# Cross-attention: probabilities rounded on ScalarE, outputs moved on VectorE, maxima negated after the transpose

### What does this kernel compute?

```python
scores = jnp.einsum('bhqd,bhkd->bhqk', q, k) / np.sqrt(HEAD_DIM).astype(np.float32)
attn = jax.nn.softmax(scores.astype(jnp.float32), axis=-1).astype(q.dtype)
out = jnp.einsum('bhqk,bhkd->bhqd', attn, v)
```

### What does the change do?

ScalarE makes the rounded part of the probabilities right after the exponential. VectorE copies the outputs from PSUM (`take_o`) between the two maxima of a group. The context subtraction moves behind the second maxima of its group. The raw maxima are transposed, and VectorE negates and splits them as it reads them back from PSUM.

```diff
@@ -614,8 +613,8 @@
 
                 def max_turn(s, b, h, bank):
 
-                    pe.wait_ge(neg_ready, 2 * b + h + 1)
-                    pe.transpose(bank[0:32, 0:Q], neg_max[:, h, :], ident[0:Q, 0:Q]).then_inc(t_mm, 1)
+                    pe.wait_ge(a_max, 16 * b + 8 * h + 8)
+                    pe.transpose(bank[0:16, 0:Q], row_max[:, h, :], ident[0:Q, 0:Q]).then_inc(t_mm, 1)
 
                 def v_part(s, n, par, job, part):
 
@@ -720,33 +719,29 @@
                     dve.tensor_reduce(row_max[:, g // 4, (g % 4) * 4 + 2 * p:(g % 4) * 4 + 2 * p + 2],
                                       row_banks(s, p)[0:Q, 0:2, 0:K], AX, ALU.max).then_inc(a_max, 1)
 
-                def negate(s, b, h):
-
-                    dve.wait_ge(a_max, 16 * b + 8 * h + 8)
-                    if s is None or s > 0:
-                        dve.wait_ge(t_mm, 2 * b + h - 1)
-                    dve.tensor_scalar(neg_max[:, h, 0:16].bitcast(F32R), row_max[:, h, :], -1.0, None, ALU.mult).then_inc(neg_step, 1)
-                    dve.wait_ge(neg_step, 2 * b + h + 1)
-                    dve.scalar_tensor_tensor(out=neg_max[:, h, 16:32], in0=row_max[:, h, :], scalar=-1.0,
-                                             in1=neg_max[:, h, 0:16], op0=ALU.mult, op1=ALU.subtract).then_inc(neg_ready, 1)
-
                 def take_turned(s, b, h, bank):
+
                     dve.wait_ge(t_mm, 2 * b + h + 1)
                     if s is None or s > 0:
                         dve.wait_ge(shift_in[h], NSD * b)
-                    dve.tensor_copy(max_t[h][:], bank[0:32, 0:Q]).then_inc(t_ready, 1)
-
-                def split_p(s, b, g):
-                    dve.wait_ge(exp_ready, NG * b + g + 1)
-                    if s is None or s > 0 or g >= 2:
-                        dve.wait_ge(pv_mm, NG * b + g - 1)
-                    dve.tensor_copy(p_hi[g % 2][:], p_f[g % 2][:]).then_inc(p_hi_ready, 1)
-                    if s == B - 1:
-                        dve.wait_ge(p_hi_ready, NG * b + g + 1)
-                        if g == 0:
-                            dve.wait_ge(p_lo_ready, NG * b)
-                        dve.tensor_tensor(p_lo[g % 2][:, 0:2, :], p_f[g % 2][:, 0:2, :], f(p_hi[g % 2][:, 0:2, :]),
-                                          ALU.subtract).then_inc(p_lo_ready, 1)
+                    dve.tensor_scalar(shift_hi[h][:], bank[0:16, 0:Q], -1.0, None, ALU.mult).then_inc(t_hi_ready, 1)
+                    dve.wait_ge(t_hi_ready, 2 * b + h + 1)
+                    dve.scalar_tensor_tensor(out=shift_lo[h][:], in0=bank[0:16, 0:Q], scalar=-1.0,
+                                             in1=f(shift_hi[h][:]), op0=ALU.mult, op1=ALU.subtract).then_inc(t_ready, 1)
+
+                def take_o(s, b, g):
+                    dve.wait_ge(pv_mm, NG * b + g + 1)
+                    if s is None or s > 0 or g >= OB:
+                        dve.wait_ge(o_out[g % OB], 16 * (NG // OB * b + g // OB))
+                    dve.tensor_copy(o_sb[g % OB][:], o_ps[0:VW, 0:REP * Q]).then_inc(o_ready, 1)
+
+                def last_p_lo(b, g):
+
+                    dve.wait_ge(p_hi_ready, NG * b + g + 1)
+                    if g == 0:
+                        dve.wait_ge(p_lo_ready, NG * b)
+                    dve.tensor_tensor(p_lo[g % 2][:, 0:2, :], p_f[g % 2][:, 0:2, :], f(p_hi[g % 2][:, 0:2, :]),
+                                      ALU.subtract).then_inc(p_lo_ready, 1)
 
                 def split_v(s, n, par, job):
                     b = v_batch(s, n)
@@ -768,45 +763,45 @@
                     dve.tensor_tensor(c_lo[par][:, cs, :], c_raw[:, cs, :], f(c_hi[par][:, cs, :]), ALU.subtract).then_inc(c_lo_ready, 1)
 
                 def emit(s, n, par, j):
+                    ahead = lambda k: None if s is None else s + k
                     for g in range(NG):
                         if g == 0 and s == -1:
                             split_k(n + 1, k_bank(1 - par, 1), 1)
-                        if g == 2:
-                            for q, k in lo_splits(s, g):
-                                split_ctx(n + k, (par + k) % 2, q)
                         if on(s, 1):
-                            row_maxima(None if s is None else s + 1, n + 1, g, 0)
+                            row_maxima(ahead(1), n + 1, g, 0)
                         if g == 0 and on(s, 1) and s != -1:
                             split_k(n + 1, k_bank(1 - par, 1), 1)
                         if g == 1 and on(s, 0):
                             take_turned(s, n, 1, ring[1 - par])
                         if g == 6 and on(s, 1):
-                            take_turned(None if s is None else s + 1, n + 1, 0, ring[par])
+                            take_turned(ahead(1), n + 1, 0, ring[par])
                         if s == B - 2 and g >= NG - DEN_PARTS:
                             i = g - (NG - DEN_PARTS)
                             part = den[:, i * NDEN // DEN_PARTS:(i + 1) * NDEN // DEN_PARTS]
                             dve.wait_ge(den_in, 16)
                             dve.reciprocal(part, part).then_inc(den_rec, 1)
+                        if g >= 2 and on(s, 0):
+                            take_o(s, n, g - 2)
+                        if g < 2 and on(s, -1):
+                            take_o(ahead(-1), n - 1, NG - 2 + g)
                         if g == 5:
                             split_v(s, n, par, 1)
-                        for q, k in lo_splits(s, g) if g != 2 else []:
-                            split_ctx(n + k, (par + k) % 2, q)
-                        if on(s, 0):
-                            split_p(s, n, g)
+                        if s == B - 1:
+                            last_p_lo(n, g)
                         if on(s, 1):
-                            row_maxima(None if s is None else s + 1, n + 1, g, 1)
-                            if g == 3:
-                                negate(None if s is None else s + 1, n + 1, 0)
-                            if g == 7:
-                                negate(None if s is None else s + 1, n + 1, 1)
+                            row_maxima(ahead(1), n + 1, g, 1)
                         if g == 1:
                             split_v(s, n, par, 0)
                         if g == 3 and on(s, 2):
                             split_k(n + 2, k_bank(par, 0), 0)
                         if g == 6:
                             split_v(s, n, par, 2)
+                        for q, k in lo_splits(s, g):
+                            split_ctx(n + k, (par + k) % 2, q)
 
                 schedule(dve, emit)
+                take_o(B - 1, B - 1, NG - 2)
+                take_o(B - 1, B - 1, NG - 1)
 
             @block.gpsimd
             def _(pool):
@@ -835,11 +830,12 @@
                         act.wait_ge(p_lo_rest, g - 1)
                     act.activation(p_f[g % 2][:], b_ps[0:KCS, :, 0:REP * Q], ACT.Exp, scale=SCALE).then_inc(exp_ready, 1)
 
-                def take_o(s, b, g):
-                    act.wait_ge(pv_mm, NG * b + g + 1)
-                    if s is None or s > 0 or g >= OB:
-                        act.wait_ge(o_out[g % OB], 16 * (NG // OB * b + g // OB))
-                    act.copy(o_sb[g % OB][:], o_ps[0:VW, 0:REP * Q]).then_inc(o_ready, 1)
+                def round_p(s, b, g):
+
+                    act.wait_ge(exp_ready, NG * b + g + 1)
+                    if s is None or s > 0 or g >= 2:
+                        act.wait_ge(pv_mm, NG * b + g - 1)
+                    act.copy(p_hi[g % 2][:], p_f[g % 2][:]).then_inc(p_hi_ready, 1)
 
                 def take_v(s, n, par, job):
                     b = v_batch(s, n)
@@ -868,10 +864,7 @@
                     for g in range(NG):
                         if on(s, 0):
                             exponentials(s, n, g)
-                        if g >= 2 and on(s, 0):
-                            take_o(s, n, g - 2)
-                        if g < 2 and on(s, -1):
-                            take_o(ahead(-1), n - 1, NG - 2 + g)
+                            round_p(s, n, g)
                         if g in (1, 4, 6):
                             take_v(s, n, par, (1, 4, 6).index(g))
                         if g in (3, 7) and on(s, 2):
@@ -880,8 +873,6 @@
                             split_ctx(ahead(k), n + k, (par + k) % 2, q)
 
                 schedule(act, emit)
-                take_o(B - 1, B - 1, NG - 2)
-                take_o(B - 1, B - 1, NG - 1)
 
 
 def phase_output(nc, x, wf_t, bias, gate_t, in_scale, out_scale, o_scr, r_scr, out, ident, wo_raw, spare,
```

More of the change, by code:

```diff
@@ L387, in phase_attention @@
         row_max = sb("a_row_max", [Q, 2, 16])
-        neg_max = sb("a_neg_max", [Q, 2, 32])
-        max_t = [sb(f"a_max_t{i}", [32, Q], F32R) for i in range(2)]
+        shift_hi = [sb(f"a_shift_hi{i}", [16, Q], F32R) for i in range(2)]
+        shift_lo = [sb(f"a_shift_lo{i}", [16, Q], F32R) for i in range(2)]
         a_ps = ps("a_ps", [P, 2, 512])
@@ L406, in phase_attention @@
         a_max = sem("a_a_max")
```

(7 more changed lines are left out.)

### Where does the old version spend its time?

The page is one execution under the profiler, slowest core; times in us unless marked ns, Lnnn a source line. Parts: engine busy times, 40 slices in busy tenths (PEclk is TensorE's granted clock), DMA queues, the critical chain, the costliest instruction groups (busy, mean ns, idle before and its releaser), DMA issues. The chain is left out here.

```text
span 1249.0 us, 18761 instructions
## 1 busy us (share of the span) xinstructions
PE 1135.2 (91%) x6232; PEld 972.9 (78%) x6232; DVE 810.0 (65%) x1081; ACT 457.1 (37%) x610; POOL 556.9 (45%) x259
## 2 busy tenths in 40 slices
PE   3999998889999999999999999998659999999996
PEld 2999997778887788788887888886447888888874
DVE  6554421677878887788778877878755555555542
ACT  5221110144534454444444454445532222222220
POOL 5111001056665555656665665566432435344331
PEclk9999998799999999999999999999788999999998
DMA  7556434544345444544454444334793433424100
GB/s 236 165 130 173 109 91 134 156 123 127 98 123 146 123 102 116 148 119 106 131 138 120 105 134 128 91 90 160 176 266 93 141 110 115 136 84 140 44 35 34
DMA packets 156929, 156.06 MB, mean 125 GB/s; under 512 B 86560, under 2 KB 142112, under 8 KB 154832
## 3 DMA queue, kind: packets, MB, share of 16 engines
q1 hardware_dynamic: 152816, 140.75, 41.7%
q0 software_dynamic: 4064, 14.68, 3.5%
HBM read 99.03 MB, written 37.39 MB: 109 GB/s over the span
## 5 line engine op out<-in xcount | busy, mean ns | idle before, releaser
L720 DVE TENSOR_REDUCE a_row_max<-a_ps 112x2 f32<-112x750 f32 x248 | 232.2, 936 | 118.9 <-PE a_ps L584 117.4
L824 POOL TENSOR_TENSOR p_buf<-a_p_f,p_buf 125x1344 fp32r<-125x1344 f32 x60 | 184.9, 3081 | 183.8 <-DVE p_buf L743 183.8
L836 ACT ACTIVATE a_p_f<-b_ps 125x1344 f32<-125x1344 f32 x128 | 165.6, 1294 | 204.7 <-PE b_ps L597 201.0
L824 POOL TENSOR_TENSOR a_p_lo<-a_p_f,p_buf 125x1344 fp32r<-125x1344 f32 x60 | 184.9, 3082 | 96.8 <-DVE p_buf L743 96.8
L584 PE MATMUL a_ps<-a_k_st,a_q_st 96*112 96x376 f32 x496 | 134.0, 352 | 40.6 <-DVE a_row_max L720 39.6
L611 PE MATMUL o_ps<-p_buf,a_v_st 125*66 125x448 f32 x384 | 142.3, 370 | 4.5 <-POOL p_buf L820 2.6
L584 PEld LDWEIGHTS a_ps<-a_k_st,a_q_st 96*112 96x112 f32 x496 | 79.4, 178 | 64.5 <-DVE a_row_max L720 57.6
L743 DVE CAST p_buf<-a_p_f 125x1344 fp32r<-125x1344 f32 x128 | 114.7, 896 | 10.4 <-PE o_ps L612 10.0
L1068 PE MATMUL o_w_ps<-o_wo_hi,o_a_hi 128*128 128x512 f32 x224 | 92.4, 412 | 14.5 <-DVE o_a_lo L1357 8.0
L597 PE MATMUL b_ps<-a_q_st,a_k_st 98*125 98x448 f32 x384 | 104.1, 380 | 0.2 <-ACT a_p_f L836 0.2
L1140 PE MATMUL o_f_ps<-o_sign,o_xs_hi 128*128 128x512 f32 x224 | 93.2, 416 | 3.2 <-DVE o_xs_lo L1293 3.2
(11 more groups left out here) (165 smaller groups left out, 2711.3 us busy)
## 6 DMA issues: line engine op xcount, KB each, us to landing
spare<-in_ctx_t SPq DMA_DIRECT2D x16, 1504.0 KB, 6.8
a_q_st<-q_scratch SPq DMA_DIRECT2D x96, 224.0 KB, 3.7
o_scratch<-a_o_sb SPq DMA_DIRECT2D x128, 115.5 KB
q_scratch<-p_buf SPq DMA_DIRECT2D x256, 56.0 KB, 1.7
a_k_st<-a_k_hi SPq DMA_DIRECT2D x256, 47.0 KB, 2.3
spare<-o_scratch SPq DMA_DIRECT2D x84, 128.0 KB, 3.3
q_x_in<-in_x POOLq DMA_DIRECT2D x16, 448.0 KB, 4.4
spare<-r_scratch SPq DMA_DIRECT2D x56, 128.0 KB, 3.5
```

Source lines behind the costliest of these rows:

```text
L720: dve.tensor_reduce(row_max[:, g // 4, (g % 4) * 4 + 2 * p:(g % 4) * 4 + 2 * p + 2], row_banks(s, p)[0:Q, 0:2, 0:K], AX, ALU.max).then_inc ...
L824: pool.tensor_tensor(p_lo[g % 2][:], p_f[g % 2][:], f(p_hi[g % 2][:]), ALU.subtract).then_inc(p_lo_ready, 1)
L836: act.activation(p_f[g % 2][:], b_ps[0:KCS, :, 0:REP * Q], ACT.Exp, scale=SCALE).then_inc(exp_ready, 1)
```

### How fast was the old version?

| what | value |
|---|---|
| time, median of 3 runs | 1250.51 us (1250.48 to 1253.34) |
| span of the profiled execution | 1249.0 us |
| TensorE busy, 330 to 450 us / 450 to 570 us / 570 to 690 us | 112.49 / 112.61 / 112.38 of 120 us, granted clock 0.99 |
| VectorE busy, same stretches | 94.98 / 95.61 / 95.40 us |
| ScalarE busy | 55.84 / 56.22 / 56.09 us |
| GpSimd busy | 73.05 / 71.69 / 71.35 us |
| context subtraction on VectorE (L768), the four that follow one another from 533.85 us | 0.93, 0.93, 1.38, 2.86 us |
| context rounding on ScalarE (L864), 128x752 | 0.82 us |
| key rest on VectorE from PSUM (L762), 128x376 | 0.54 us |
| turned maxima copied from PSUM (L737) | 0.25 us |
| last slot, rounding on VectorE (L743) from 866.58 and 869.17 us | 1.54 and 1.80 us |

### Faster or slower?

Run time went down by 2.3%.

The changed kernel takes 1221.15 us (median of 4 runs, 1219.56 to 1225.71) against 1250.49 us before: a ratio of 0.9766, 95% interval 0.9745 to 0.9787. The profiled execution is the slowest of the four (1225.71 us, span 1224.0 us). Two executions further down, one of an experiment's kernel (1841.09 us) and one of the kernel before (1592.23 us), ran in a slower state, and the ratios leave them out.

The account below looks back on a forecast made before the run. The prediction took TensorE to set the pace in the attention, idling almost only for row maxima. From 1250.5 us it took 10 us over 13 slots and nothing for the last slot, giving about 1241 us, range 1225 to 1256 us.

Parts of the forecast that it names:

- 1.75 us in all: Attention, TensorE waits per slot after the change: about 0.2, 1.05 and 0.5 us, in place of 2.5 us.
- 3.8 us into a group: Attention group after the change: GpSimd starts about here, right behind ScalarE's rounding, and works until about 6.9 us.
- 3.5 to 5.3 us: Attention group length; ScalarE's added rounding of about 1.25 us beside an exponential of 1.29 us was to stay below it.
- 2.5 us per slot: Attention before the change: TensorE's wait for row maxima in each slot of some 40.3 us, 20.0 us in 326 us.
- all the change can win there, some 35 us: Attention phase: TensorE's waits for the row maxima, about 2.5 us per slot, taken as the most to be won.
- the sum had 10: 13 attention slots: waits of 1.75 us in place of 2.5 us per slot win 10 us.
- nothing in sum: Last slot: ScalarE's 2.6 us per group against 2.5 us, and 2 us back from the lost negation, cancel out.
- 2 us for this: Last slot: the negation taken off VectorE gives back 2 us.
- 2.6 us per group: Last slot after the change: what ScalarE needs per group, where a group took 2.5 us before.
- The rival of 1270 us: Attention: four blocked subtractions cost TensorE 1 us each, 4 us per slot instead of 2.5, 20 us more; slower given 0.19.

### Why was the prediction wrong?

**Direction and cause held, the size did not.** The forecast was 1241 us, 9 us faster, with a range of 1225 to 1256 us; measured were 1221.15 us, 29.3 us faster. The main cause of the outcome is that TensorE waits less for row maxima which stand on VectorE behind GpSimd's long subtraction: the weight load's waits for them fell from 41.9 to 23.2 us over 292 to 760 us. A smaller part is that its clock no longer falls after the longest of these waits. How much hangs on GpSimd's instruction in all is shown by the kernel before with that instruction cut to 32 of 448 columns and VectorE's list of work left as it was: it took 1193.08 us beside 1252.26 us.

**What the forecast had right.** It said that VectorE stands still while GpSimd works, and that after the change all four context subtractions per slot would do so. They do: 2.77, 2.83, 1.74 and 1.70 us, where the kernel before has 0.93, 0.93, 1.38 and 2.86. This agrees with the Trainium skill, "SBUF — State Buffer", section "Who interferes with whom": a VectorE instruction with two SBUF inputs contends with a GpSimd instruction that reads SBUF, and a reduction on this chip never does. The maxima, read from PSUM, keep 0.92 to 0.94 us beside GpSimd in every kernel here. TensorE's waits after the change were foreseen at 0.2, 1.05 and 0.5 us per slot, 1.75 us in all; the weight load's rows show 0.28, 0.85 and 0.79, 1.9 us in all. On the way there two readings were off. GpSimd was put at 3.8 us into a group and began at 2.7 to 3.0 us, so two of the four subtractions stood for 0.8 us only. And a group of the kernel before was put at 3.5 to 5.3 us, where its groups take 4.1 to 9.1 us; ScalarE has room in them all the same.

**The failed step: what the waits of the kernel before cost.** The prediction put them at 2.5 us per slot, "all the change can win there, some 35 us", and set its 1.75 us against them. The 2.5 us came from the matmul's wait rows. Those leave out what overlaps: the weight load waits first. Here is the one long wait of a slot before, and the short one ahead of it:

```profile
502.46 0.27 PEld L584 LDWEIGHTS a_ps<-a_k_st,a_q_st 96*112 96x112 f32 x2 [1.03 <-DVE a_row_max L720]
502.46 0.60 PE L584 MATMUL a_ps<-a_k_st,a_q_st 96*112 96x376 f32 x2 [0.66 <-DVE a_row_max L720]
...
511.15 0.27 PEld L584 LDWEIGHTS a_ps<-a_k_st,a_q_st 96*112 96x112 f32 x2 [2.31 <-DVE a_row_max L720]
511.15 0.60 PE L584 MATMUL a_ps<-a_k_st,a_q_st 96*112 96x376 f32 x2 [2.00 <-DVE a_row_max L720]
```

Measured against a slot in which nothing waits (37.26 us, GpSimd cut down), a slot before lost 3.65 us and a slot after loses 2.00 us. So the difference was 1.65 us per slot and not 0.75, which gives 21.5 us over slots 1 to 13 where the sum had 10. The term that was mis-sized is the 2.5 us: waits followed at full length were set against a view's shorter ones. Besides, the sum stopped at 13 slots: slot 0, which it left out, gave 3.1 us.

**What was missing in the sum: the clock.** In 4 of the 13 slots TensorE's granted clock fell after the 2.0 us wait. Windows of the kernel before behind that wait, in a slot with a fall and in the next slot without one (busy PE, PEld, DVE, ACT, POOL; granted clock; DMA):

```profile
469.00:472.00 3.00, 3.00 (x10) 2.99 (x11) 1.48 (x2) 0.00 (x0) 2.38 (x1) 0.50 0.63 146
511.00:514.00 3.00, 2.85 (x16) 2.75 (x17) 1.72 (x3) 0.22 (x1) 2.06 (x1) 1.00 0.66 139
```

0.50 is 1.2 GHz, 1.00 is 2.4 GHz. The Trainium skill, "TensorE: Matmul & The Clock Gate", section "Part 1: The HAM clock gate", states these two levels and that the gate follows how busy TensorE has been. These rows agree on the levels, and the fall came behind a wait, though not behind each such wait. The exponentials of groups 2 and 3 are 7.52 us apart without a fall and 9.06 with one, so a fall costs 1.5 us, four of them 6 us of the 21.5. The changed kernel has none. What looked like a busy engine in that stretch, PE 3.00 of 3.00 us, was an engine at half its speed.

**Which parts brought it.** Taken out of the changed kernel, the swap (rounding on ScalarE, output copy on VectorE) gives back 26 to 28 us (1248.94), the turning (raw maxima transposed, negated from PSUM) 16 to 18 us (1238.85), and the late place of the context subtraction nothing (1220.51 with the early place). Put alone into the kernel before, the swap wins about 13 us (1239.11) and the turning about 2 us (1249.77), 15 us in sum where both together win 29. The parts need each other. The turning takes the small waits away and leaves the 2.0 us one, after which the clock fell in 12 of 13 slots instead of 4, at 1.5 us each, which ate its gain. The swap shortens the 2.0 us wait to 1.4 us, and none of slots 1 to 13 then has a fall. The trace shows how: rounding on ScalarE doesn't queue behind VectorE's work. If the weight load's earlier waits in the slot are taken off, GpSimd's instruction of group 1 begins 7.5 to 7.7 us into the slot where VectorE rounds (the kernel before, and with the turning alone) and 7.0 to 7.1 us where ScalarE does (with the swap alone, and changed with the early subtraction). That is 0.4 to 0.7 us earlier, and the long wait loses 0.6 us.

**The last slot: "nothing in sum".** It and the change of phase gave 5.2 us. About 3.0 us of it are the slot's first two groups, whose exponentials begin 4.95 and 3.15 us apart before and 2.55 and 2.54 us after; with the negation put back into the changed kernel they are 5.57 and 3.51 us apart. The forecast had 2 us for this, and set against it 2.6 us per group after the change where it took 2.5 us before, 0.8 us in eight groups, so even its own figures left 1.2 us. But the last groups before took 2.84 us, bound by VectorE, which makes another 0.9 us in sum: a rounding that stood behind GpSimd and a rest of the probabilities, one after the other. The other 1.3 us lie between the last exponential and the output phase, and their cause was not looked into.

```profile
869.17 1.80 DVE L743 CAST p_buf<-a_p_f 125x1344 fp32r<-125x1344 f32 x1
871.00 1.09 DVE L748 TENSOR_TENSOR a_p_lo<-a_p_f,p_buf 125x896 fp32r<-125x896 f32 x1
```

After the change ScalarE sets the pace, and it doesn't stand behind GpSimd: 2.54 us per group, as its rows in the last slot after show.

```profile
848.18 1.29 ACT L831 ACTIVATE a_p_f<-b_ps 125x1344 f32<-125x1344 f32 x1
849.50 1.32 ACT L838 CAST p_buf<-a_p_f 125x1344 fp32r<-125x1344 f32 x1
850.72 1.29 ACT L831 ACTIVATE a_p_f<-b_ps 125x1344 f32<-125x1344 f32 x1
```

**The rival of 1270 us** supposed that each of the four blocked subtractions costs TensorE 1 us, 4 us of waiting per slot. All that a slot loses after the change is 2.00 us: VectorE stands mostly where TensorE has other work to do.

**What stays open.** The same wait of 2.0 us was followed by a fall in 4 of 13 slots of the kernel before, in 8 of 13 with the rounding restored on VectorE, and in 12 of 13 with the turning alone, in one trace of each. Why so often in one and so seldom in the other was not tested.

### What carries over to other kernels?

When a VectorE instruction is longer than its own work and ends just after a GpSimd one, ask what stands behind it, not how long it is: standing costs only where the bottleneck's next input is queued behind it. Move work to ScalarE or read from PSUM where that queue matters, even if it takes more engine time. To size what waits cost, compare the spacing of equal steps with one that doesn't wait, or read the weight load's waits and the granted clock of the stretch behind them; the matmul's wait rows alone gave 2.5 us per slot here where 3.65 us were lost, some 0.5 us of them to the clock.

### What did the runs show of the hardware?

What shorter waits gain can be lost again to the clock: with the maxima turned first, nothing else changed, and falls in 12 of 13 slots instead of 4, TensorE's weight loads waited 10.8 us less over 468 us, and the kernel gained 2 us.

Which of the two engines stands is not told by the starts in the profile alone. With the rounding restored on VectorE, GpSimd's instruction and VectorE's subtraction came out like this:

```profile
501.26 4.57 POOL L809 TENSOR_TENSOR p_buf<-a_p_f,p_buf 125x1344 fp32r<-125x1344 f32 x1 [2.95 <-DVE p_buf L735]
```

```profile
501.95 0.93 DVE L760 TENSOR_TENSOR x_or_context_lo<-spare,x_or_context_hi 128x752 fp32r<-128x752 f32 x1
...
504.12 2.42 DVE L735 CAST p_buf<-a_p_f 125x1344 fp32r<-125x1344 f32 x1
```

The subtraction began 0.69 us after GpSimd's instruction and still took its plain 0.93 us; GpSimd took 4.57 us in place of 3.08, and the rounding that came later stood behind it. How far behind GpSimd's start VectorE's instruction begins doesn't decide it. In the changed kernel one that began 0.36 us after GpSimd's start stood for the whole of GpSimd's instruction, and one that began 1.04 us after it did not stand at all:

```profile
260.02 3.10 POOL L819 TENSOR_TENSOR a_p_lo<-a_p_f,p_buf 125x1344 fp32r<-125x1344 f32 x1
...
260.38 3.54 DVE L763 TENSOR_TENSOR x_or_context_lo<-spare,x_or_context_hi 128x752 fp32r<-128x752 f32 x1
```

```profile
726.45 4.93 POOL L819 TENSOR_TENSOR p_buf<-a_p_f,p_buf 125x1344 fp32r<-125x1344 f32 x1 [2.37 <-ACT p_buf L838]
...
727.49 0.92 DVE L763 TENSOR_TENSOR x_or_context_lo<-spare,x_or_context_hi 128x752 fp32r<-128x752 f32 x1
```

The Trainium skill, "SBUF — State Buffer", section "SBUF: two separate sides", says that whichever starts first has the shared ports for its whole instruction. That one of the two stands and the other keeps its plain time is what these rows show; that it is the later one they show only in part, when the start is taken from the profile. What decides it stays open.
